# Cross attention output by two-head blocks with ones columns, norms as GpSimd powers, normalisations on ScalarE, and a new order

**Profiler page.** How to read it: one execution, slowest core, us unless ns; L and a number is a source line. 1 busy time by engine, 2 the same in 40 slices (tenths; PEclk the granted TensorE clock), 3 DMA queues, 4 the chain that set the end, 5 groups by cost and what they waited for, 6 DMA issues and landing times.

```text
span 634.9 us, 16358 instructions
## 1 busy us (share of the span) xinstructions
PE 564.1 (89%) x6371; PEld 401.6 (63%) x6376; DVE 552.7 (87%) x1278; ACT 414.7 (65%) x1061; POOL 238.7 (38%) x154
## 2 busy tenths in 40 slices
PE   5979789999999997999998999798989998997745
PEld 3666455588667765757756767674576786675633
DVE  3999999998888879889799978999978769999887
ACT  1435426785797696596686697697769964924724
POOL 1010342441524165173372347407326625514221
PEclk9999979999999999999999999998999999997876
DMA  9700010000300110020020020003001020000000
GB/s 311 313 2 9 2 34 18 10 4 1 84 2 2 34 28 1 1 59 3 5 54 2 3 59 3 2 2 105 2 3 34 13 57 2 2 18 1 2 18 17
DMA packets 12813, 20.92 MB, mean 33 GB/s; under 512 B 1473, under 2 KB 7873, under 8 KB 12609
## 3 DMA queue, kind: packets, MB, share of 16 engines
q1 hardware_dynamic: 12304, 19.63, 10.4%
q10 hardware_dynamic: 432, 0.25, 0.2%
HBM read 11.49 MB, written 1.05 MB: 20 GB/s over the span
## 4 chain that ended last, share of the span: by engine, by line
PE 54%; DVE 32%; issue 6%; ACT 6%; POOL 1%; DMA 1%; another core or an unknown queue 0%; DVEq 0%; SPq 0%; ACTq 0%
PE ps L715 8%; PE ps L777 6%; PE ps L698 5%; PE ps L871 4%; PE ps L846 3%; PE ps L664 3%; PE ps L805 3%; PE ps L817 3%; PE ps L790 3%; DVE rot_a L1309 3%; PE ps L835 3%; ACT probs_l L990 2%; PE ps L824 2%; DVE newton L1300 2%; DVE rot_a L1296 2%
## 5 line engine op out<-in xcount | busy, mean ns | idle before, releaser
L990 ACT ACTIVATE probs_l<-ps,neg_max_l 128x128 f32<-128x128 f32 x256 | 90.9, 383 | 12.1 <-DVE neg_max_l L1317 10.7
L602 POOL TENSOR_TENSOR probs_l<-probs_l,row_sum_l 128x1024 f32<-128x1024 f32 x32 | 61.6, 1925 | 96.7 <-DVE row_sum_l L1325 96.7
L595 POOL TENSOR_TENSOR rot_a<-rot_a,rot_b 128x1024 f32<-128x1024 f32 x32 | 75.9, 2372 | 43.0 <-DVE rot_b L1297 42.5
L938 ACT ACTIVATE probsT<-ps 128x512 f32<-128x512 f32 (+1 forms) x96 | 47.6, 530 | 32.7 <-PE ps L698 32.3
L777 PE MATMUL ps<-w_qkv,hT_l 128*128 128x512 f32 x128 | 66.5, 613 | 2.1 <-DVE hT_l L1281 1.4
L927 ACT ACTIVATE probs<-probs 128x1232 f32<-128x1232 f32 x32 | 39.7, 1242 | 35.4 <-DVE probs L1163 19.1
L973 ACT ACTIVATE squares<-ps 128x512 f32<-128x512 f32 x64 | 38.5, 609 | 31.0 <-PE ps L777 16.5
L990 ACT ACTIVATION_READ_ACCUMULATOR probs_l<-ps,neg_max_l 128x1 f32 x256 | 57.0, 223 | 0.0
L698 PE MATMUL ps<-ident,probs 128*128 128x128 f32 x320 | 50.5, 287 | 5.7 <-ACT probs L927 5.5
L573 POOL TENSOR_TENSOR probs<-probs,neg_max 128x1232 f32<-128x1232 f32 x16 | 36.9, 2306 | 47.8 <-DVE neg_max L1173 47.8
L1296 DVE TENSOR_TENSOR rot_a<-ps,rot 128x512 f32<-128x512 f32 x64 | 43.7, 683 | 10.7 <-ACT squares L973 10.2
(11 more groups left out here) (156 smaller groups left out, 1376.0 us busy)
## 6 DMA issues: line engine op xcount, KB each, us to landing
v_win<-v_win SPq DMA_DIRECT2D x56, 128.0 KB, 2.4
bias_t<-score_bias SPq DMA_DIRECT2D x1, 2464.0 KB, 18.1
layer_w<-layer SPq DMA_DIRECT2D x2, 900.0 KB, 10.6
w_qkv<-wqkv SPq DMA_DIRECT2D x2, 768.0 KB, 9.3
x_res<-x SPq DMA_DIRECT2D x4, 256.0 KB, 6.3
v_flat<-value_tables SPq DMA_DIRECT2D x4, 208.0 KB, 3.0
probs_l<-rot SPq DMA_DIRECT2D x1, 768.0 KB, 6.5
out<-x_res SPq DMA_DIRECT2D x3, 256.0 KB, 2.3
```

The source lines that it names most:

```text
L595: g.tensor_tensor(rot_a[:, t], rot_a[:, t], rot_b[:, t % 2], ALU.add).then_inc(rot_added.sem, 1)
L602: g.tensor_tensor(w, w, row_sum_l[:, t].unsqueeze(2).to_broadcast([P, LH, P]), ALU.mult).then_inc(probs_ready.sem, 1)
L938: a(probsT[:, first * P:end * P], ps.bank(it, "PT", t, n)[:, 0:(end - first) * P], ACT.Copy).then_inc(ps.empty(it, "PT", t, n), 1)
L990: last = a(probs_l[:, t % 2, tile(hd)], ps.bank(it, "S", t, half)[:, tile(c)], ACT.Exp, bias=neg_max_l[:, t, hd:hd + 1], accum_out=row_sum ...
```

**Starting point.**

- median of 3 runs: 644.09 us (643.1 to 644.41)
- profiled execution, first to last instruction: 634.9 us
- TensorE (PE) matmuls busy: 564.1 us, 89%
- VectorE (DVE) busy: 552.7 us, 87%
- ScalarE (ACT) busy: 414.7 us, 65%
- GpSimd (POOL) busy: 238.7 us, 38%
- chain that ended last: PE 54%, DVE 32%, issue 6%, ACT 6%

**Computes.**

```python
# stages A and C: softmax over 77 keys for each of 16 heads of 8, then heads joined and one output product
attn = softmax(q @ k.T + bias)            # [16, 512, 77]
out  = (attn @ v) -> [512, 128] @ Wo
# local attention, per layer
q, k = l2norm(q) * q_scale, l2norm(k) * k_scale       # over 64
q, k = rotary_xpos(q, k)
o = softmax(mask(q @ look_around(k).T)) @ look_around(v)
# layer norm before stages A and C and in each feed-forward
h = (h - mean) / sqrt(var + 1e-5)
```

**Change tried.** The output of cross attention is cut into 17 blocks of two heads, whose tables have 32 columns: eight values and a column of ones for each head, and 14 of nothing. The result, with channels as rows, is copied to SBUF by ScalarE, turned back to tokens as rows by TensorE (for two tiles at a time), divided by its own sums on VectorE, turned once more, copied by ScalarE, and goes into the output product. The inverse norms of the local layers are GpSimd powers, one for each tile, and GpSimd multiplies by them. The normalisations of x before stages A and C (X), of the input of the local layers (Z in stage A) and of the feed-forward (F) are ScalarE activations with a scale and an offset; GpSimd works out the offset. The orders of all engines and of the banks are new. By these strings the quarters of TensorE's order hold 32, 19, 30 and 49 of the K units before, and 33, 13, 1 and 83 after.

```diff
-OUTPUT_STEPS = sorted(((i, g, c, c == g * GK // P, i + 1 == len(PAIRS) or PAIRS[i + 1][0] != g) for i, (g, c) in enumerate(PAIRS)),
-                      key=lambda s: (s[2] - s[1] * GK // P, s[1]))
+HP = 2
+OG = H // HP
+CHUNK_GROUPS = [(c * P // (HP * SK), (min((c + 1) * P, H * SK) - 1) // (HP * SK) + 1) for c in range(FK)]
+PAIRS = [(g, c) for c, (first, end) in enumerate(CHUNK_GROUPS) for g in range(first, end)]
+CHUNK_PAIRS = [(PAIRS.index((first, c)), PAIRS.index((end - 1, c)) + 1) for c, (first, end) in enumerate(CHUNK_GROUPS)]
+GROUP_CHUNKS = [[c for n, c in PAIRS if n == g] for g in range(OG)]
+STRIP_STEPS = [[(g, c) for g in range(s, OG, 4) for c in GROUP_CHUNKS[g]] for s in range(4)]
+OUTPUT_STEPS = [steps[n] for n in range(max(len(steps) for steps in STRIP_STEPS)) for steps in STRIP_STEPS if n < len(steps)]
+OW = HD + 1
+TURNS = ((0, 1), (2, 3))
...
-        yield from ([(("VF", n), 1)] for n in range(len(CHUNKS)))
+        yield [(("VF",), 1)]
     for t in range(TILES):
         yield from ([(("PT", t, n), 1)] for n in range(len(CHUNKS)))
+        if t == TILES // 2:
+            yield [(("OX", 0), 1)]
+        yield [(("O", t), 1)]
         if t == TILES // 2 and len(parts(it)) > 1:
-            yield [(("Y", 0), 1)]
-        yield [(("O", t), 1)]
+            yield [(("OT", 0), 1)]
+    if len(parts(it)) > 1:
+        yield [(("Y", 0), 1)]
+    yield [(("OX", 1), 1)]
+    yield [(("OT", len(parts(it)) - 1), 1)]
     yield [(("Y", len(parts(it)) - 1), 1)]
 
...
+        v_flat = sb("v_flat", [P, 2, len(PAIRS), 32])
         probs = sb("probs", [P, 2, FK * P])
         probsT = sb("probsT", [P, FK * P])
         neg_max = sb("neg_max", [P, TILES, H])
         oT = sb("oT", [P, S])
-        inv_sum = sb("inv_sum", [P, P])
+        o_raw = sb("o_raw", [P, 2, 2, P])
+        inv_sum = sb("inv_sum", [P, 2, H])
+        o_out = oT.rearrange("p (t d) -> p t d", t=TILES)
 
 
...
+        norm_sq = sb("norm_sq", [P, 2, 2 * LH, 2])
+        guarded = sb("guarded", [P, TILES, 2 * LH])
+        inv_norm = sb("inv_norm", [P, TILES, 2 * LH])
 
 
...
+            def inverse_root(name, it, normalised):
+                pool.wait_ge(*spread_ready[name](it, 0))
+                if it.index:
+                    pool.wait_ge(*normalised(before(it)))
+                step(g.tensor_tensor(root[name][:, 0], spread[name][:, 0], minus_half[:, 0:TILES], ALU.pow))
+                g.tensor_tensor(offset[name], neg_mean[name], root[name][:, 0], ALU.mult).then_inc(root_ready[name].sem, 1)
 
             def feed_root(stream, feed, i):
                 some = slice(feed.tiles[0], feed.tiles[-1] + 1)
                 pool.wait_ge(*spread_ready[stream](feed, i))
-                g.tensor_tensor(root["Z"][:, i, some], spread["Z"][:, i, some], minus_half[:, some], ALU.pow).then_inc(root_ready[stream].sem, 1)
+                if stream == "Z" and i == 0 and feed.item.index and before(feed.item).stage == "A":
+                    pool.wait_ge(*block_in_ready(before(feed.item)))
+                power = g.tensor_tensor(root["Z"][:, i, some], spread["Z"][:, i, some], minus_half[:, some], ALU.pow)
+                if feed.item.stage == "A":
+                    step(power)
+                    power = g.tensor_tensor(offset["Z"], neg_mean["Z"], root["Z"][:, 0], ALU.mult)
+                power.then_inc(root_ready[stream].sem, 1)
 
             def cross_units(it):
                 xb = x[:, it.batch]
-                inverse_root("X", it, 0)
+                inverse_root("X", it, h_ready)
                 yield
                 if it.stage == "A":
...
+                    pool.wait_ge(*norms_guarded(it, t))
+                    g.tensor_tensor(inv_norm[:, t], guarded[:, t], minus_half, ALU.pow).then_inc(norms_inverted.sem, 1)
+                    yield
                     for k in halves:
                         pool.wait_ge(*ps.drained(it, "QK", t, k))
                     g.tensor_tensor(rot_a[:, t], rot_a[:, t], rot_b[:, t % 2], ALU.add).then_inc(rot_added.sem, 1)
+                    yield
+                    pool.wait_ge(*norms_inverted(it, t))
+                    pool.wait_ge(*rot_added(it, t))
+                    qk = rot_a[:, t].rearrange("p (h d) -> p h d", d=LD)
+                    g.tensor_tensor(qk, qk, inv_norm[:, t].unsqueeze(2).to_broadcast([P, 2 * LH, LD]), ALU.mult).then_inc(qk_ready.sem, 1)
                     yield
 
             def output_units(it):
@@ -610,7 +648,7 @@
                     pool.wait_ge(*ps.full(before(it), "hT"))
                 g.tensor_tensor(h_l[:, :, half], yb[:, :, half], one.unsqueeze(1).to_broadcast([P, TILES, D // 2]), ALU.mult).then_inc(lo_ready.sem, 1)
                 yield
...
-                    for n, (a, b) in enumerate(CHUNKS):
-                        to = opens(it, "VF", n)
-                        for c in range(a, b):
-                            start = c * P % SK
-                            last = mm(to[:, tile(c - a)], keys_in[:, s, start:start + P], wv, start=True, stop=True)
-                        last.then_inc(ps.fill(it, "VF", n), 1)
-                        yield
+                    to = opens(it, "VF")
+                    for c, (first, end) in enumerate(CHUNK_GROUPS):
+                        start, pairs = c * P % SK, CHUNK_PAIRS[c]
+                        last = mm(to[:, pairs[0] * HP * HD:pairs[1] * HP * HD], keys_in[:, s, start:start + P],
+                                  wv[:, first * HP * HD:end * HP * HD], start=True, stop=True)
+                    last.then_inc(ps.fill(it, "VF"), 1)
+                    yield
+
+                def turn_back(pair):
+                    for t in TURNS[pair]:
+                        pe.wait_ge(*ps.drained(it, "O", t))
+                    to = opens(it, "OX", pair)
+                    for n, t in enumerate(TURNS[pair]):
+                        for region in range(2):
+                            last = tr(to[:, tile(2 * n + region)], o_raw[:, n, region], ident)
+                    last.then_inc(ps.fill(it, "OX", pair), 1)
+
+                def turn(part):
+                    some = parts(it)[part]
+                    for pair in range(2):
+                        if TURNS[pair][0] in some:
+                            pe.wait_ge(*ps.drained(it, "OX", pair))
+                    to = opens(it, "OT", part)
+                    for t in some:
+                        last = tr(to[:, tile(t - some[0])], o_out[:, t], ident)
+                    last.then_inc(ps.fill(it, "OT", part), 1)
 
                 def finish(part):
                     some = parts(it)[part]
-                    for t in some:
-                        pe.wait_ge(*ps.drained(it, "O", t))
+                    pe.wait_ge(*ps.drained(it, "OT", part))
                     pe.wait_ge(o_in, 16)
...
                             last = tr(to[:, tile(c - a)], probs[:, t % 2, tile(c)], ident)
                         last.then_inc(ps.fill(it, "PT", t, n), 1)
                         yield
-                    if t == TILES // 2 and len(parts(it)) > 1:
-                        finish(0)
+                    if t == TILES // 2:
+                        turn_back(0)
                         yield
                     for n in range(len(CHUNKS)):
                         pe.wait_ge(*ps.drained(it, "PT", t, n))
                     if t == 0 and st == "A":
-                        for n in range(len(CHUNKS)):
-                            pe.wait_ge(*ps.drained(it, "VF", n))
+                        pe.wait_ge(*ps.drained(it, "VF"))
                     elif t == 0:
                         pe.wait_ge(*value_tables_loaded[s](it))
                     to = opens(it, "O", t)
-                    for part in range(2):
-                        of = flat_ones if part else v_flat[:, s]
-                        for i, grp, c, first, final in OUTPUT_STEPS:
-                            last = mm(to[32 * grp:32 * grp + 32, tile(part)], of[:, i], probsT[:, tile(c)],
-                                      start=first, stop=final, tile_position=(0, 32 * grp), skip_group_check=True)
+                    for grp, c in OUTPUT_STEPS:
+                        strip, region = 32 * (grp % 4), grp // 4
+                        last = mm(to[strip:strip + 32, tile(region)], v_flat[:, s, PAIRS.index((grp, c))], probsT[:, tile(c)],
+                                  start=(c == GROUP_CHUNKS[grp][0]), stop=(c == GROUP_CHUNKS[grp][-1]), tile_position=(0, strip), skip_group_check=True)
                     last.then_inc(ps.fill(it, "O", t), 1)
                     yield
+                    if t == TILES // 2 and len(parts(it)) > 1:
+                        turn(0)
+                        yield
+                if len(parts(it)) > 1:
+                    finish(0)
+                    yield
+                turn_back(1)
+                yield
+                turn(len(parts(it)) - 1)
+                yield
                 finish(len(parts(it)) - 1)
                 yield
 
...
```

(182 more changed lines are left out.)

39 lines of the change are left out of this document (18 added, 21 removed), and 73 rows, old and new, of the table ORDER.

**Effect.** Change in run time: -7.1%.

The changed kernel takes 596.52 us (median, 595.96 to 597.02), the kernel before 643.6 us in the same comparison (641.95 to 644.41). The ratio is 0.9291 with a 95% interval of 0.925 to 0.9332: 47 us less. In the timed runs span and time differ by about 2 us (595.0 and 596.89 us in the profiled execution of the changed kernel). The profile of before, with a span of 634.9 us, is of the quicker kind, and the two profiles differ by 39.9 us; against 639 us the gain would be 42 us and not 47.

What follows compares the result with a forecast made beforehand. The prediction took TensorE to bound the kernel over most of its length, with VectorE close behind. Its terms, 12 + 18 + 6 - 2 = 34 us less, gave 610 us, with a range of 592 to 631.

Steps and rivals of the forecast that it cites:

- less work on TensorE: TensorE's cross-attention output: fewer output-block instructions, 27 us less, against 96 added transposes, 15 us back; net 12 us less.
- moved K units: Middle two quarters of TensorE's order: 14 units in place of 49, 21 us moved to the end, 18 us counted.
- VectorE's relief: VectorE loses norm products, reciprocals, Newton steps and normalisations; about 6 us of TensorE's 71 us idle time comes back.
- a longer way at the end: From output block to output product, two more copies and two more turns cost about 2 us at the end.
- 27 us less for the output blocks: Cross-attention output on TensorE: 1088 instructions in place of 1664, at the same price each, 27 us less.
- 15 us back for the transposes: TensorE gains 96 transposes, 64 back and 32 again, at 0.16 us each, so 15 us come back.
- The rival, GpSimd: Power and product queue ahead of the probabilities' scaling: 76 us more, two thirds delaying TensorE, 652 us; slower had 0.07.

**Why the prediction had the right side and range but the wrong shares.**

The prediction was 610 us, in a range of 592 to 631; measured were 596.52 us. It forecast 34 us less and 47 us were gained. Its sum was 12 us from less work on TensorE, 18 us from moved K units, 6 us of TensorE's waiting recovered by VectorE's relief, less 2 us for a longer way at the end.

**The main cause of the gain**, as far as these runs show it, is that VectorE stops limiting the kernel, in an order that hides GpSimd's added time. VectorE's busy time fell from 552.7 to 439.4 us. With 77 us of reductions that nobody reads put on VectorE in the changed kernel it took 651.84 us, 55 us more. With only the norms and their product moved from VectorE to GpSimd, in the old order, the kernel took 678.57 us beside 642.8 us: 36 us slower, GpSimd with 28% of the chain. In the changed kernel the same GpSimd work has 5% of the chain. Replacing GpSimd's power by a product took 26 us off in the old order (652.13 us) and nothing in the new (597.72 us). How much the new order would bring without the relief stays open.

**TensorE's work, 12 us: about right.** The prediction had 27 us less for the output blocks and 15 us back for the transposes. On the chain a block of output products takes 1.25 us where it took 1.89, 20 us over 32 tiles, and 96 transposes at 0.11 us give 10.6 us back: net 10 us. Both terms were too large, as they were taken from busy times of whole rows, and the errors cancel. That TensorE pays its time in full is true of the new order, where the longer blocks put back cost 18 us for some 20. It was not true of the kernel before, where leaving out 30 us of products brought 12 us: VectorE, 87% busy, went from 32% to 40% of the chain, and the mean granted clock fell from 0.962 to 0.946 of 2.4 GHz. The prediction called TensorE the bound and VectorE close behind, and then reckoned only with the first.

**The K units, 18 us: missed.** A K unit is two matmuls on constants whose result nobody reads, and the prediction took 0.6 us for it, two matmuls at the mean duration of the row. The chain has 0.11 us for each, as the next one starts long before the last has ended. And with the 49 units of the middle two quarters left out of the kernel before it took 642.13 us beside 642.8 (ratio 1.0002, 0.9964 to 1.0039): a gain of 2 us at most. The granted clock of the middle fell with them, from 1.00 to 0.94 in the 60 us from 300 us, so it stays open whether they had cost nothing or had paid for themselves with clock. Leaving units out was not tried in the new order, where TensorE is 96% busy or more from 60 to 420 us, at a granted clock of 1.00 and with only 19 units there. The Trainium skill, Perfetto Trace Analysis, section Identifying the Most-Contended Engine, says that the busy share of matmuls is not a good measure of how close a kernel is to the roofline, because pipelined TensorE instructions look smaller in the trace. The trace agrees that they overlap, but here the duration of one looks larger than what it costs: a mean of 300 ns beside 0.11 us on the chain.

**VectorE's relief, 6 us: the step that failed.** The prediction took TensorE's idle time, 71 us, as all that VectorE's relief could give back, and counted 6 us of it. What the runs showed in its place is a second engine that shares the limit: VectorE had 32% of the chain and has 16%, and 77 us put back on it cost 55 us. The idle time itself fell by only 15 us (634.9 - 564.1 against 595.0 - 539.0). TensorE's busy time fell as well, by 25 us, of which the work just counted explains 10. The mean granted clock was 0.962 of 2.4 GHz before and 0.972 after, which may account for a part of the other 15 (634.9 x 0.038 = 24 us short of the full clock against 595.0 x 0.028 = 17). Some of it shows in groups that did not change: the 320 transposes of the cross attention's probabilities fell from 50.5 to 43.9 us of busy time. The rest is left open. Either way, idle time was no measure of what the second engine's relief could give. Of the 47 us about 10 belong to TensorE's work at its price in the new order; the other 37, the remainder and not a measurement, go to VectorE's relief and the new order together, the clock included. The two cannot be told apart further by these runs. That the new order alone makes most of the gain is a rival that stands untested: it was not tried without the relief, since its units are those of the changed kernel, and the 55 us for 77 put back hold for one place in VectorE's queue. Nor were ScalarE's normalisations and the shorter reciprocals tried alone, together nearly half of the 113 us that VectorE lost. The 2 us for a longer way at the end were not tested either.

**The rival, GpSimd: right in mechanism, wrong in its condition.** It was to be slower, 652 us, if two thirds of 76 us on GpSimd delayed TensorE; by its own numbers that is 51 us on top of 610, so 661. GpSimd grew by 152 us, twice the 76, which held 2.4 us a tile for a power and a product together. They take 4.82 us: 2.91 for the power of 16 columns and 1.91 for the product of 1024. In the old order, with the three steps of a tile as one unit, this does what the rival said: TensorE's transposes wait 20.5 us for the scaling of probabilities behind it. In the changed kernel, with an order that lets the scaling in between, they wait 0.3 us.

So that the total came within 14 us was in part luck: two errors of opposite sign met, 18 us for the K units that no run showed, and some 30 us too few for VectorE and the order.

**What to carry to other kernels.**

Where two engines are both near 90% busy and share the chain, a cut on one pays only in part (here 12 of 30 us), and the first engine's idle time does not bound what the relief of the second can give. Work moved to a slow engine must be priced with the order of its queue: some 150 us more on GpSimd made the kernel 36 us slower in one order, and the 85 us of its power cost 26 us there and nothing that could be measured in the other, so test a move and an order together, not one at a time. Price TensorE instructions by how they follow each other on the chain. Take fillers out of a kernel before counting them as a cost, and look at the granted clock when you do: here it fell from 1.00 to 0.94 where they went, and the time stayed.

**What the runs showed of the hardware.**

The cost of a GpSimd power goes by columns. One of 128x16 took 2914 ns, one of 128x4 took 1015 ns (the roots of X and F), an estimate from the two of 158 ns a column beside some 0.4 us fixed; one of 128x2 took 746 ns, where that estimate gives 699. A product of 128x1024 took 1905 ns, that is under 2 ns a column. VectorE had needed 1270 ns for this product in the kernel before, so GpSimd takes 1.5 times as long. The Trainium skill, GPSIMD Engine Reference, section Performance versus the Vector engine, gives a ratio of 1.96 for an add of two tensors of 2048 columns; the measured 1.5 is for another operation and size, and no run here has that add on both engines.

ScalarE's normalisation of 128x128 took 500 and 532 ns (h and h_l) where VectorE's took 404 and 518 ns. All 80 take 33.4 us of ScalarE for 32.7 us of VectorE, and VectorE spends 7.2 us on the negated means that they need.

TensorE's granted clock fell where TensorE was left with less to do. In the kernel before, the 60 us from 300 us had 54.80 us of matmuls at a granted clock of 1.00; without the K units there it was 53.45 us at 0.94, and with GpSimd holding up the local layers 48.35 us at 0.89.
